# Two parts of a decoder kernel in one block: the barrier between the attention front and the six layers replaced by semaphores

**Trace summary.** The page is one execution under the profiler, slowest core; times in us unless marked ns, Lnnn a source line. Parts: engine busy times, 40 slices in busy tenths (PEclk is TensorE's granted clock), DMA queues, the critical chain, the costliest instruction groups (busy, mean ns, idle before and its releaser), DMA issues.

```text
span 1802.4 us, 77413 instructions
## 1 busy us (share of the span) xinstructions
PE 1631.2 (91%) x32727; PEld 1364.9 (76%) x32727; DVE 1537.9 (85%) x3223; ACT 1189.2 (66%) x2281; POOL 1361.9 (76%) x971
## 2 busy tenths in 40 slices
PE   6688869889899999999999999999999999999996
PEld 4445547778788888788888788887888887888875
DVE  6588679988888998889989899988899998899982
ACT  4455646666676676676668667766777775686763
POOL 4355557788778887778878788887888787788863
PEclk9789979999999999999999999999999999999998
DMA  3644211111311210312212121213112122111111
GB/s 103 257 157 171 77 43 47 44 41 35 102 41 47 60 44 26 108 44 53 55 41 84 53 53 43 61 35 102 41 47 61 44 84 61 41 39 49 40 44 53
DMA packets 81130, 118.48 MB, mean 66 GB/s; under 512 B 41691, under 2 KB 55188, under 8 KB 80660
## 3 DMA queue, kind: packets, MB, share of 16 engines
q1 hardware_dynamic: 80210, 113.27, 21.5%
q10 hardware_dynamic: 578, 0.26, 0.1%
HBM read 38.72 MB, written 21.32 MB: 33 GB/s over the span
## 4 chain that ended last, share of the span: by engine, by line
PE 75%; issue 5%; DVE 4%; POOL 1%; DMA 1%; ACT 0%; SPq 0%; DVEq 0%; ACTq 0%; POOLq 0%
PE banks L1182 10%; PE banks L1195 9%; PE banks L1100 9%; PE banks L1102 7%; PE banks L1101 7%; PE banks L1144 7%; PE banks L1157 5%; PE banks L1122 4%; PE banks L1112 4%; PE banks L1240 4%; PE banks L1212 2%; PE banks L1214 2%; PE banks L1213 2%; PE banks L1083 1%; DVE stream L1644 1%
## 5 line engine op out<-in xcount | busy, mean ns | idle before, releaser
L1436 POOL TENSOR_TENSOR qk_c<-qk_c,qk_s 128x1024 f32<-128x1024 f32 x192 | 459.1, 2391 | 174.8 <-DVE qk_s L1531 174.5
L1444 POOL TENSOR_TENSOR qk_c<-qk_c,nrm 128x1024 f32<-128x1024 f32 x192 | 362.4, 1903 | 60.6 <-DVE nrm L1579 60.6
L1520 DVE TENSOR_TENSOR qk_c<-banks,rot 128x512 f32<-128x512 f32 x384 | 261.9, 682 | 44.8 <-ACT sq L1307 44.0
L1100 PE MATMUL banks<-high,xT 128*128 128x512 f32 x576 | 277.4, 482 | 16.9 <-DVE qk_s L1531 10.7
L1347 ACT COPY pT<-banks 128x512 f32<-128x512 f32 x192 | 112.6, 587 | 226.6 <-PE banks L1157 226.6
L1531 DVE TENSOR_TENSOR qk_s<-banks,rot 128x512 f32<-128x512 f32 x384 | 261.8, 682 | 0.0
L1307 ACT ACTIVATE sq<-banks 128x512 f32<-128x512 f32 x384 | 237.2, 618 | 24.3 <-PE banks L1102 15.3
L1102 PE MATMUL banks<-high,xT 128*128 128x512 f32 x576 | 238.1, 413 | 0.7 <-issue 0.6
L1101 PE MATMUL banks<-low,xT 128*128 128x512 f32 x576 | 236.5, 411 | 0.6 <-issue 0.6
L1538 DVE TENSOR_REDUCE ssq<-sq 128x16 f32<-128x1024 f32 x192 | 232.5, 1211 | 0.0
L1182 PE MATMUL banks<-pT,v_own 64*64 64x32 f32 x6144 | 193.3, 220 | 22.7 <-issue 22.7
(11 more groups left out here) (158 smaller groups left out, 3670.5 us busy)
## 6 DMA issues: line engine op xcount, KB each, us to landing
v_back<-v_own SPq DMA_DIRECT2D x96, 384.0 KB, 3.6
front_raw<-in_L_ffn_Wqkv_dram SPq DMA_DIRECT2D x18, 512.0 KB, 5.5
v_back<-v_own SPq DMA_DIRECT2D x72, 128.0 KB, 2.4
w_high<-high SPq DMA_DIRECT2D x15, 512.0 KB, 2.7
w_low<-low SPq DMA_DIRECT2D x15, 512.0 KB, 4.0
high<-w_high SPq DMA_DIRECT2D x15, 512.0 KB, 5.2
low<-w_low SPq DMA_DIRECT2D x15, 512.0 KB, 6.3
wo<-in_L_ffn_Wo_dram SPq DMA_DIRECT2D x6, 512.0 KB, 5.0
```

The source lines that it names most:

```text
L1100: pe.matmul(bank[n % 2][:, :], xT[:, 1, lo:lo + P], w_hi[:, col:col + 512], start=True, stop=False)
L1436: pool.tensor_tensor(x, x, qk_s[:, kind, :], ALU.add).then_inc(s["rotd"], 1)
L1444: pool.tensor_tensor(x, x, bcast(nrm[:, t % 2, HEADS * kind:HEADS * (kind + 1)], 2, DH), ALU.mult).then_inc(s[("qn", "kn")[kind]], 1)
L1520: dve.tensor_tensor(qk_c[:, t % 2, kind, 512 * half:512 * half + 512].rearrange("p (h d) -> p h d", d=DH), bank[n % 2][:, :].rearrange("p ...
```

**Timings so far.**

| | us |
|---|---|
| median of 3 runs | 1796.56 |
| lowest and highest run | 1796.25, 1800.12 |
| span of the profiled execution (its time from first to last instruction) | 1802.4 |
| front, up to the restart after the barrier | 229 |

**Task.**

```python
x = x + _L0_attn_ref(_layernorm(x), W_query, W_key, W_value)             # causal, one head
x = x + _L0_xattn_ref(ctx, ctx, _layernorm(x), fm_w, fm_b, fc_w, fc_b)   # 16 heads, 77 context rows
x = x + _L0_ffn_ref(_layernorm(x), Wqkv, q_scale, k_scale, Wo, ...)
# _L0_ffn_ref:
for i in range(6):
    x = attn_layer(shift_tokens(x), Wqkv[i], q_scale[i], k_scale[i], Wo[i]) + x   # 16 heads of 64, windows of 32
    x = ffn_layer(shift_tokens(x), ln_g[i], ln_b[i], W1[i], b1[i], W2[i], b2[i]) + x
```

**Patch.** The two functions no longer open blocks. Each defines five programs and returns them, and `decoder` opens one block in which each engine runs its program of the front and then that of the stack. Nothing meets between them but what the semaphores say:

- Eight tiles of the stack that its first steps write (`xT`, `xs_part`, `sq`, `qk_c`, `qk_s`, `ssq`, `nrm`, `root_c`) are allocated in `decoder`, so they share no memory with the front. In return the front's `pa` and `paT` (self attention, long done by then) lie in `qk_s`. All other tiles of the stack lie over tiles of the front as they did.
- `copy_x` waits, for the first tile of each of the first four rows, for `rows_in`, which DVE's `finish_row` now raises.
- Of the memsets only that of `xT` stays ahead of the rounds. The other four are now `zero_edges`, the first thing in POOL's `body` at t = 0. It waits for all 16 `combine`, for four `rows_in` and for the four `skip` DMAs, that is, until no tile of the front is in use.
- The wait for all five memsets moves: on PE from the start to the first `transpose_q`, on ACT to the first `store_values`. PE's start waits for one memset and for 15 additions of the front. SP has the wait ahead of its ten loads.

```diff
 def decoder(nc, a, out):
+        for name, shape, dt in (("xT", ...), ("xs_part", ...), ("sq", ...), ("qk_c", ...), ("qk_s", ...), ("ssq", ...),
+                                ("nrm", ...), ("root_c", ...)):
+            k[name] = sb(name, shape, dt)
+        for name in ("rows_in", "front_added", "front_combined", "front_low", "front_skip"):
+            k["s_" + name] = ctx.enter_context(nc.semaphore(name))
         with ExitStack() as part:
-            front(nc, part, a, k)
+            first = front(nc, part, ctx, a, k)
         with ExitStack() as part:
-            stack(nc, part, a, k, out)
+            second = stack(nc, part, a, k, out)
+            with nc.Block() as block:
+                @block.sync
+                def _(sp):
+                    first[0](sp)
+                    second[0](sp)
...
 def front
-    pa = sb("pa", [P, 2, SEQ])
-    paT = sb("paT", [P, 2, SEQ])
+    pa, paT = (k["qk_s"][:, n, :].rearrange("p (a s) -> p a s", a=2) for n in range(2))
...
             def finish_row(b):
-                    dve.tensor_scalar(stream[:, i, :], pre[:, i, :], mv[:, i, 0:1], lw[:, i:i + 1],
+                    last = dve.tensor_scalar(stream[:, i, :], pre[:, i, :], mv[:, i, 0:1], lw[:, i:i + 1],
                                       ALU.subtract, ALU.mult)
+                last.then_inc(s_rows, 1)
...
 def stack, sync_program
+            sp.wait_ge(s["zeroed"], 5)
             load_wo(0)
...
 tensor_program
             bank_turn(2 + half, "qT_r", 2 * t + half + 1)       # transpose_q
+            if t == 0 and half == 0:
+                pe.wait_ge(s["zeroed"], 5)
...
-            pe.wait_ge(s["zeroed"], 5)
+        pe.wait_ge(s["zeroed"], 1)
+        pe.wait_ge(k["s_front_added"], BATCH * GPB - 1)
         rounds(body)
...
 scalar_program
+            if t < BATCH * GPB and t % GPB == 0:                 # copy_x
+                act.wait_ge(k["s_rows_in"], t // GPB + 1)
+            if t == 0 and n == 0:                                # store_values
+                act.wait_ge(s["zeroed"], 5)
-            act.wait_ge(s["zeroed"], 5)
...
 pool_program
+        def zero_edges():
+            pool.wait_ge(k["s_front_combined"], BATCH * GPB)
+            pool.wait_ge(k["s_rows_in"], BATCH)
+            pool.wait_ge(k["s_front_skip"], 16 * BATCH)
+            pool.memset(kT[:, :, 0:WIN], 0.0).then_inc(s["zeroed"], 1)
+            pool.memset(f_x[0:1, 0, D // 2:D], 0.0).then_inc(s["zeroed"], 1)
+            pool.memset(v_back[0:WIN, 0, :], 0.0).then_inc(s["zeroed"], 1)
+            pool.memset(f_h[:, 2, :], 1.0).then_inc(s["zeroed"], 1)
         def body(it, j, t):
+            if t == 0:
+                zero_edges()
             normalise(t - 1, 0)
```

More of the change, by code:

```diff
@@ L24 @@
 PAIRS = HEADS // 2
+NROOT = 2 * HEADS
 FF = 341
@@ L391, in queries_and_values @@
                 if b == 0:
-                    pe.wait_ge(s_prepped, 1)
+                    prepare_features()
                 else:
-                    pe.wait_ge(s_pa, GPB * (b - 1) + 3)
-                pe.wait_ge(s_xnT, b + 1)
-                pe.matmul(bank[4][:, :], mqk[:, :], xnT[:, b % 2, :], start=True, stop=True).then_inc(s_qp_p, 1)
-                for j in range(GPB):
-                    last = pe.matmul(bank[5][:, P * j:P * j + P], xnT[:, b % 2, P * j:P * j + P], wvT[:, :],
-                                     start=True, stop=True)
@@ L400, in queries_and_values @@
-                last.then_inc(s_va_p, 1)
-            def scores_row(b):
-                pe.wait_ge(s_qp, b + 1)
-                for i in range(GPB):
-                    if i == 2:
-                        pe.wait_ge(s_va, b + 1)
-                    if i == 3 and b > 0:
-                        pe.wait_ge(s_pa, GPB * b)
-                    pe.matmul(bank[3 + i][:, 0:P * (i + 1)], qp[:, P * i:P * i + P], xnT[:, b % 2, 0:P * (i + 1)],
-                              start=True, stop=True).then_inc(s_sc, 1)
@@ new lines, in scalar_program @@
+                    for c in range(4):
+                        round_weights(b - 1, c)
+            else:
+                value_exps()
+                copy_query(0)
+        query_exps(0)
+        for m in range(PAIRS_X + LAG + 3):
+            if 0 <= m - 1 < PAIRS_X:
+                pair_exp(m - 1)
+            if 0 <= m - LAG < PAIRS_X:
+                copy_pair(m - LAG, 0)
+            if 0 <= m - LAG - 1 < PAIRS_X and (m - LAG - 1) % 2 == 1:
+                copy_out((m - LAG - 1) // 2)
+            if 0 <= m - LAG < PAIRS_X:
+                copy_pair(m - LAG, 1)
+            if m % 8 == 4 and m // 8 + 1 < BATCH:
+                copy_query(m // 8 + 1)
+            if m % 8 == 6 and m // 8 + 1 < BATCH:
+                query_exps(m // 8 + 1)
+            if m < PAIRS_X and m % 2 == 0:
+                round_weights(2 + m // 8, (m % 8) // 2)
@@ L901, in stack @@
     f_h = sb("f_h", [P, 3, SEQ])
+    xT, xs_part, sq, qk_c, qk_s, ssq, nrm, root_c = (
+        k[n] for n in ("xT", "xs_part", "sq", "qk_c", "qk_s", "ssq", "nrm", "root_c"))
     st = sb("st", [P, GPB, 6])
@@ new lines, in body @@
+        def body(it, j, t):
+            if t == 0:
+                zero_edges()
+            normalise(t - 1, 0)
+            if j == 1:
+                normalise_ffn(it - 2)
+            normalise(t - 1, 1)
+            if j == 0:
+                ffn_product(it - 3, 1)
+            rotate(t, 0)
+            if j == 1:
+                low_ffn(it - 2)
+            if j == 3:
+                ffn_product(it - 2, 0)
+            low_x(t + 3)
+            rotate(t, 1)
+            if j == 0:
+                ffn_product(it - 3, 2)
+            normalise_prob(t - 2, 0)
+            normalise_prob(t - 2, 1)
```

2249 lines of the change are left out of this document (1113 added, 1136 removed).

**After the run.** Run time went down by 0.78%.

The changed kernel takes 1784.67 us in the median of six runs (1779.66 to 1791.80), and the kernel before, in six runs beside them, 1799.81 (1796.25 to 1807.07). The ratio is 0.9922, with a 95% interval of 0.9895 to 0.9949: 14 us less, between 9 and 19. The forecast was 1788.0 us and a gain of 8.5. The direction held and the median lies in the range of 1784.3 to 1794.0, but only 0.4 us above its lower end; the gain was larger in this measurement than forecast, and the interval just misses 8.5. The same kernel measured again, twelve runs beside 35 of the kernel before, had a median of 1793.02 against 1800.56 and a ratio of 0.9953 (0.9935 to 0.9972), that is, 8.5 us.

What follows compares the result with a forecast made beforehand. The prediction took PE (94% busy) and DVE (89%) to lead the layers, and DVE's 8.58 us pause to bound the seam's gain. Terms 8.54 + 0 + 0 + 0 + 0 = 8.5 us took 1796.56 to 1788.0 us, range 1784.3 to 1794.0.

Steps and rivals of the forecast that it cites:

- The head under `finish_row`: At the seam, the first tile's copy-to-square work runs beside DVE's last front work; gain 8.54 us, 1.0 us to spare.
- the uncovered head: At the seam, second rival's worst case: head runs in series behind DVE, gain 3.5 us, 1793.1 us; rival's chance 0.16.
- `zero_edges`: On POOL at the stack's start, four memsets end 0.7 us before `rotate` is released; cost 0, at most 1.0 us.
- SP's loads: At the stack's start, ten loads begin at 230.6 us and are issued 1.4 us before the shift of v; cost 0.
- The clock in the filling: While the stack's pipeline fills, PE's granted clock stays as it was; cost and gain 0.
- the first rival: PE's clock stays high through the filling, saving 1.4 us more at two projections: gain 9.9 us, 1786.7 us; chance 0.22.
- The transfer to the median: Whole kernel: the 8.5 us worked out on the profiled execution also comes off the three-run median, 1796.56 to 1788.0 us.
- its own sign: Prediction is wrong if the stretch from tile 0 to the end changes by more than 2 us.
- the third rival: Layers lose 12.1 us through new phase or addresses, mean clock 0.011 lower: 1800.2 us and more; chance 0.06.

Runs made afterwards that it cites:

- the undoing runs: Changed kernel with PE, ACT and POOL awaiting all five memsets: ratio 1.0013 to the kernel before; or first tile's `copy_x` awaiting all four rows: 0.9986.

**Why the prediction was right, and where it was not.**

- **The head under `finish_row`: right, and with more to spare than forecast.** DVE's first instruction follows its last one of the front at once. The seam is 8.68 us shorter by the traces, against 8.54 in the sum. The spare time was 2.2 us and not 1.0: the 5.11 us of the head had been read at the low clock, and under `finish_row` it ran at the high one. Hidden work costs nothing either way, so the sum did not suffer; the undoing runs give 0.4 us for the barrier, 3.0 more for the memsets (both together 3.4, forecast 3.5 for the uncovered head) and 5.1 for the cover.
- **`zero_edges`: right.** It ended 0.49 us before `rotate` was released, where 0.7 was worked out, and 1.2 us of forced lateness reached nobody.
- **SP's loads: right.** They began behind the memsets, and the last was issued 2.2 us before the shift of v.
- **The clock in the filling: near nothing, as forecast, but by two halves.** It was low in the first tile (0.50 from 229.5 to 238), as the forecast took it and not as the first rival had it; the second tile began 10.92 us after the first, against 10.46 before. The low stretch of the second tile (0.53 at 250.5 before) did not come back: 1.00 from 240 to 250, and the third tile began 9.78 us after the second, against 10.73. Together that is the 0.5 us of gain at the third tile. PE's pause ahead of the low stretch was 3.27 us, a little above the 1 to 3 foreseen. Kept high by force, it gains 1.2 us over tile 0 and gives them back within tile 1.
- **The transfer to the median: the weak step.** "Nothing in it that the change touches explains that, so I put the same difference on the median" held for the difference, but the text took the layers to be as long as before within 2 us, and said that it is wrong if they are not. In the two profiled executions they differ by 9.9 us, so by its own sign this step failed. The sign was too narrow: two executions of the changed kernel differ by 7 us in this stretch. The cause in the rows is the granted clock, and over 35 runs of one kernel it moves the time by 11.3 us for 0.01. That price stands in the third rival (11 us); what was not drawn from it is that single executions differ by as much as the change. The three runs that were shown span 3.9 us, the later 35 span 18, and the median of the three, 1796.56, which the forecast started from, lies 4 us under that of the 35. So that the first median, 1784.67, fell into the range was in part luck; the later one, 1793.02, is in it too, near the other end.
- **The third rival missed the larger danger.** It feared new addresses and a new phase: the addresses showed no gain and no clear loss (1.0021, with 1 just inside the interval), and the layers' stretch in the changed kernel is not longer than before. What can cost 35 us was not in the text: how many instructions PE's program has ahead of the layers. The change took two branches out of it and came off unharmed, which no row of before would have told.
- **Open** is why the first six runs of the changed kernel were faster than the later twelve by 9 us, of which the clock accounts for 4.7; whether they ran on another chip was not looked at. The gain that all of this bears out is 8.7 us at the seam; the 14 us of the first measurement contain something more that is not shown to be the change's.

**What to carry to other kernels.**

Where two parts meet at a barrier, look for the engine that ends last in the first part and begins last in the second, here DVE: the gain is its pause, provided that the other engines can run the next part's head beside its last work, and a barrier's own cost (0.4 us here) is the small part of it. Give the tiles that the head writes memory of their own, and put the initialisations that must wait for the old memory ahead of the first instruction that needs them, not ahead of everything. Before a small gain or loss is believed in a kernel of this length, look at the granted clock of each run, and at the pauses of PE without a semaphore: some instructions more or less ahead of a long program of small products were worth four times the edit here.

**What the runs showed of the hardware.**

- **The place of PE's instructions counts.** 36 instructions more ahead of the layers cost 35 to 38 us of 1790 (1.0148 and 1.0165 against 0.9953), at either of two places, and 256 more cost nothing (0.9935). Some 30 us of the loss are pauses without a semaphore (71.7 us in all, then 101.2 and 101.8), the most of them ahead of small products of some 0.22 us each: 43 us became 54 and 56 ahead of the products with the values, 10.5 became 32 ahead of the scores. That the packets of 256 are the reason is inferred.
- **A mean clock 0.01 lower goes with 11 to 12 us more** in this kernel, in 35 runs of one program that did the same work and in twelve of another. In nine traces with the same layers PE's products took 1446.7 to 1462.5 us and DVE's instructions 1375 in each.
- **These four memsets on POOL were not slowed by a busy DVE:** 0.32, 0.14, 0.94 and 0.52 us beside `cos_part`, `square_sum` and `sin_part`, against 0.32, 0.14, 0.94 and 0.51 beside an idle DVE.
